# Key-tile maxima in two halves of four heads, the interleaved loop from sweep unit 58 instead of 64, result rows turned right behind the last values

**Profile.** The page is one execution under the profiler, slowest core; times in us unless marked ns, Lnnn a source line. Parts: engine busy times, 40 slices in busy tenths (PEclk is TensorE's granted clock), DMA queues, the critical chain, the costliest instruction groups (busy, mean ns, idle before and its releaser), DMA issues. The chain is left out here.

```text
span 1936.7 us, 49733 instructions; the slowest of 8 cores (1924.9 to 1936.7 us)
## 1 busy us (share of the span) xinstructions
PE 1772.3 (92%) x19589; PEld 707.8 (37%) x19589; DVE 1747.2 (90%) x2871; ACT 1648.7 (85%) x3196; POOL 1233.9 (64%) x1862
## 2 busy tenths in 40 slices
PE   4348689999999999999999999999999999999997
PEld 3113123333333343334333333333333433334334
DVE  5876989999999999999999989999999999999913
ACT  3114119999999999999999979999999999999995
POOL 6223857667776777667776757677766777677700
PEclk9558558999999999999999989999999999999999
DMA  9995596444344444444365774443444434444231
GB/s 300 329 332 156 120 158 143 118 126 119 103 128 120 118 123 118 118 123 124 102 144 140 126 149 133 115 123 107 124 127 120 111 112 133 115 120 119 79 99 27
DMA packets 247721, 261.49 MB, mean 135 GB/s; under 512 B 97022, under 2 KB 220535, under 8 KB 243775
## 3 DMA queue, kind: packets, MB, share of 16 engines
q1 hardware_dynamic: 228453, 251.16, 47.0%
q10 hardware_dynamic: 19034, 7.16, 2.2%
HBM read 249.92 MB, written 8.33 MB: 133 GB/s over the span
## 5 line engine op out<-in xcount | busy, mean ns | idle before, releaser
L694 DVE CUSTOM_DVE_ANT_0 swept<-X,adj_row 128x1024 f16<-128x1024 f32 x1248 | 1461.9, 1221 | 45.0 <-PE X L727 37.7
L1152 ACT ACTIVATE prob<-S 128x512 f32<-128x512 f32 x2704 | 1403.3, 594 | 26.4 <-PE S L1229 14.6
L1249 PE MATMUL O<-prob,v_pad 128*32 128x256 f32 x10816 | 866.5, 392 | 19.3 <-ACT o_sb L1180 19.3
L1229 PE MATMUL S<-q_blk,k_res 60*128 60x256 f16 x5408 | 866.1, 274 | 17.5 <-ACT S L1166 6.7
L727 PE MATMUL X<-mk,mq 40*128 40x512 f16 x2496 | 769.8, 395 | 18.4 <-DVE m_part L694 15.2
L653 POOL TENSOR_TENSOR sums<-sums 128x512 f32<-128x512 f32 (+4 forms) x520 | 315.7, 607 | 353.6 <-DVE sums L691 318.8
L727 PEld LDWEIGHTS X<-mk,mq 40*128 40x128 f16 x2496 | 229.1, 94 | 550.7 <-DVE m_part L694 355.4
L655 POOL TENSOR_SCALAR sums<-sums 128x512 f32<-128x512 f32 (+4 forms) x520 | 364.3, 701 | 45.5
L1229 PEld LDWEIGHTS S<-q_blk,k_res 60*128 60x128 f16 x5408 | 308.2, 95 | 140.9 <-ACT prob L1152 97.5
L1249 PEld LDWEIGHTS O<-prob,v_pad 128*32 128x32 f32 x10816 | 213.6, 108 | 310.8 <-issue 283.5
L658 POOL TENSOR_TENSOR sums<-sums 128x512 f32<-128x512 f32 (+3 forms) x416 | 288.9, 695 | 34.8
(11 more groups left out here) (108 smaller groups left out, 473.6 us busy)
## 6 DMA issues: line engine op xcount, KB each, us to landing
adj_key<-in_adj_keys SPq DMA_DIRECT2D x338, 256.0 KB, 4.0
adj_row<-in_adj SPq DMA_DIRECT2D x156, 512.0 KB, 4.1
row<-in_adj_own SPq DMA_DIRECT2D x26, 1664.0 KB, 11.8
adj_end<-in_adj SPq DMA_DIRECT2D x52, 128.0 KB, 2.2
mq<-q_planes SPq DMA_DIRECT2D x49, 64.0 KB
out_planes<-o_sb SPq DMA_DIRECT2D x192, 9.0 KB
q_blk<-q_planes SPq DMA_DIRECT2D x78, 32.0 KB
k_res<-k_planes SPq DMA_DIRECT2D x15, 128.0 KB
```

Of the source, the lines that this page charges most:

```text
L694: nc.vector.tensor_tensor_reduce(out=swept[u % 2][:], in0=X[u % 2][:], in1=adj_row[gi % 3][:].rearrange("p (a b) -> p a b", a=2), scale=1. ...
L1152: nc.scalar.activation(prob[born(j, d // 4) % QR][:, d % 4, :], S[b][:], ACT.Exp, scale=2.0).then_inc(s_e[b], 1)
L1229: done = nc.tensor.matmul(S[b][:, t * QB:(t + 1) * QB], k_res[base:base + KR, d // 2, (2 * s + t) * P:(2 * s + t + 1) * P], q_blk[n % 2][b ...
L1249: done = nc.tensor.matmul(O[32 * d:32 * d + 32, 0:QB], v_pad[:, 2 * s + t, 4 * q + d, :], prob[born(j, q) % QR][:, d, t * QB:(t + 1) * QB] ...
```

**Timings so far.**

| What | us |
|---|---|
| median time of 3 runs | 1934.93 |
| the profiled execution, span of its slowest core | 1936.7 |
| spans of the eight cores | 1924.9 to 1936.7 |
| busy TensorE, VectorE, ScalarE, GpSimd | 1772.3, 1747.2, 1648.7, 1233.9 |
| VectorE, ScalarE and TensorE busy in the 400 us from 600 to 1000 | 392.5, 394.3, 394.4 |
| the same from 1000 to 1400 | 383.1, 384.2, 389.7 |
| last sweep ahead of the loop starts, first one in the loop starts | 277.24, 285.74 |
| four steps at the end, from one bias copy to the next (1897.64 to 1901.91) | 4.27 |
| last copy out of `O`, last addition of result rows | 1914.70, 1934.44 |

**Computes.**

```python
h = jnp.maximum(_layernorm(x, axis=-1), 0.0)
# second layer; n = 3327, d = 128, h = 8
q = (x @ Wq.T).reshape(d, n, h)
k = (x @ Wk.T).reshape(d, n, h)
v = (x @ Wv.T).reshape(d, n, h)
a = jnp.einsum('dnh,dmh->dnm', q, k) * d ** -0.5
a = a + spatial_encoding + edge_encoding      # both are adj
a = jax.nn.softmax(a, axis=2)
out = jnp.einsum('dnm,dmh->dnh', a, v).reshape(n, h * d)
return out @ Wo.T
```

**Change tried.** The maxima of a query tile are reduced, split, turned, stored and loaded in two halves of four heads each, the first half at units 44 to 53 of its own 52-unit tile and the second at units 53 to 59; TensorE waits for the second half only at the fifth head. `LEAD` goes from 64 to 58, and the score rows of an extra head move 2 to 5 units forward with it. Ahead of the loop ScalarE's queue no longer loads the second piece of the values (five heads); it issues the stores of planes and values earlier, and SyncE's queue loads all eight heads in the first eight steps of the loop. At the end tiles 2 and 3 are read back during the last steps, all four tiles are turned and multiplied right behind the last values in the same block, and the 32 rows in which the last stores matter are loaded afterwards, computed again and written over. Half of the last stores go out on ScalarE's queue. The core of the diff:

```diff
-    XB, XG, ENDS = 52, NT // 2, 4
+    XB, XG, ENDS = 52, NT // 2, 3
...
-    LEAD = 64
+    LEAD = 58
...
-    CLOSED, TURNED, STORED, LOADED = 1, 3, 4, 7
+    HH = GH // 2
+    CLOSED, TURNED, STORED, LOADED = (44, 52 + 1), (49, 52 + 3), (50, 52 + 4), (53, 52 + 7)
...
+                            if w == 128 and u % XB == CLOSED[0] - 2:
+                                max_planes(pool, x, 0)
...
+            def max_reduce(dve, x, half):
+
+                heads = slice(HH * half, HH * (half + 1))
+                dve.wait_ge(s_t, XB * x + (XB if half else CLOSED[0]))
+                dve.wait_ge(s_lr, 4 * x + 3 + half)
+                nc.vector.tensor_reduce(m_full[half][:], m_part[x % 2][:].rearrange("p (t d) k -> p t d k", t=2)[:, :, heads, :], AX.X, ALU.max).then_inc(s_mr[half], 1)
+
+            def max_turn(dve, x, half):
+
+                dve.wait_ge(s_mp[half], x + 1)
+                dve.wait_ge(s_st[half], x * 64 + 64)
+                nc.vector.transpose(m_tr[half][:], m_pln[half][:].rearrange("p a d t -> p (a d t)")).then_inc(s_tr[half], 1)
...
+            def close_maxima(dve, u):
+
+                for half in range(2):
+                    x, at = divmod(u - CLOSED[half], XB)
+                    if 0 <= x < NX and at == 0:
+                        max_reduce(dve, x, half)
+                    x, at = divmod(u - TURNED[half], XB)
+                    if 0 <= x < NX and at == 0:
+                        max_turn(dve, x, half)
...
                                                    accum_out=m_part[x % 2][:, GH * t + d, c:c + 1]).then_inc(s_t, 1)
-                if x and v == CLOSED:
-                    max_reduce(dve, x - 1)
-                if x and v == TURNED:
-                    max_turn(dve, x - 1)
+                close_maxima(dve, u)
...
-                XU, XV, XP, QN = 16, 27, 45, LEAD - 18
+                XU, XV, XP, QN = 14, 25, 40, LEAD - 18
...
                         if i == 4:
-                            act.wait_ge(s_vz, 6)
-                        if i >= 4:
-                            group_values(act, 0, 1, range(2 * (i - 4), min(5, 2 * (i - 3))))
-                    store_last(act)
-                    store_planes(act, NW - 2)
-                    store_values(act, NW - 2)
+                            store_last(act)
+                            store_planes(act, NW - 2)
+                        if i == 5:
+                            store_values(act, NW - 2)
...
+                def load_fixed(eng, i):
+                    eng.dma_start(fix_in[SEG * i:SEG * (i + 1), :, :], bass.AP(oh_t, (FIRST_ROW + i) * P, [[SEG_STEP * P, SEG], [GP, H + 1], [1, P]])).then_inc(s_fin, 16)
...
+                        def load_late(t):
+
+                            if t == EARLY:
+                                wait(sp, s_xs, 16)
+                                for par in range(2):
+                                    wait(sp, s_os[par], 128 * ((NG * NBL - par) // 2))
+                            sp.dma_start(oh_in[t - EARLY][:], oh_rows[t * TE:(t + 1) * TE + 1, :, :]).then_inc(s_again[t - EARLY], 16)
...
+                        def store_rows():
+                            for t in range(NE):
+                                wait(sp, s_add, t + 1)
+                                sp.dma_start(out[t * TE:(t + 1) * TE, :], res[:, t, :]).then_inc(s_out, 16)
...
+                        def take_maxima(n, half):
+                            wait(sp, s_st[half], 64 * (n + 1) + 64)
+                            if n >= 2:
+                                fills_done(JB * (n - 1) - 1)
+                            if n:
+                                wait(sp, s_mx[half], 64 * n)
+                            load_maxima(n, half)
...
                             if p == STEPS - 4 * JB:
                                 early_loads()
+                            if p == STEPS - 4 * JB + AFTER + 7:
+                                load_late(EARLY)
...
+                                    take_maxima(n, 0)
+                            for n in range(p // (4 * JB), p // (4 * JB) + 4):
+                                if n < NG * NBL and p == step_of[XB * n + LOADED[1]]:
+                                    take_maxima(n, 1)
...
                             max_loads(sp, u)
-                            if u == XB + LOADED:
...
+                                wait(sp, s_t, u - 2)
+                            if u == 12:
+                                max_keys(sp, 0, 2)
+                            if u == 18:
+                                max_queries(sp, 0, 1, 1)
+                            if u == LOADED[0]:
+                                take_maxima(0, 0)
...
-                            if 1 <= p < 4:
-                                group_values(sp, 0, 1, [p + 4])
+                            if p < GH:
+                                group_values(sp, 0, 1, [p])
...
+                        wait(sp, s_fx, 16)
                         for par in range(2):
                             wait(sp, s_os[par], 64 * NG * NBL)
+                        for i in range(FR):
+                            load_fixed(sp, i)
+                        store_rows()
+                        wait(sp, s_out, 16 * NE)
+                        wait(sp, s_fadd, 1)
+                        sp.dma_start(bass.AP(out.tensor, FIRST_ROW * F, [[F, FO], [SEG_STEP * F, SEG], [1, F]]), fix_res[:]).then_inc(s_out, 16)
...
                     @block.scalar
                     def _(act):
@@ -1180,6 +1281,18 @@
...
+                        def normalise(t):
+                            if t < EARLY:
...
+
+                        def combine(t):
+                            for j in range(2):
+                                heads = slice(4 * j, 4 * j + 4)
+                                if t == 0:
+                                    dve.wait_ge(s_tr4, j + 1)
+                                    nc.vector.tensor_scalar(oh_part[0][:, heads, :], turned_heads(0, j)[:, :, 0:TE], give[:, 0:1], None, ALU.mult).then_inc(s_pt, 1)
+                                    dve.wait_ge(s_pt, j + 1)
+                                else:
+                                    dve.wait_ge(s_tp, 2 * (t - 1) + j + 1)
+                                if t >= 2 and j == 0:
+                                    dve.wait_ge(s_prod, t - 1)
+                                nc.vector.scalar_tensor_tensor(oh_T[t % 2][:, heads, :], turned_heads(t, j)[:, :, 1:TE + 1], give[:, 1:2],
+                                                               oh_part[t % 2][:, heads, :], ALU.mult, ALU.add).then_inc(s_sel4, 1)
+
+                        def add_rows(t):
+                            dve.wait_ge(s_prod, t + 1)
+                            nc.vector.tensor_tensor(res[:, t, :], x1s[:, t, :], X[1][0:TE, t % 2, 0:F], ALU.add).then_inc(s_add, 1)
+
...
                             nc.vector.tensor_copy(*bias_ready(dve, j)).then_inc(s_b[j % 3], 1)
-                            t, turn = divmod(j - (JOBS - 8), 4)
-                            if 0 <= t < EARLY and turn == 0:
-                                dve.wait_ge(s_early, 16 * (2 * EARLY + 3))
...
+                            nc.vector.tensor_tensor(fix_in[:, heads, :], fix_in[:, heads, :], fix_rec[:].unsqueeze(1).to_broadcast((SEG * FR, 4, P)), ALU.mult).then_inc(s_fno, 1)
+                        add_rows(NE - 2)
+                        add_rows(NE - 1)
+                        for j in range(2):
+                            heads = slice(4 * j, 4 * j + 4)
+                            dve.wait_ge(s_fpart, j + 1)
+                            nc.vector.scalar_tensor_tensor(fix_T[:, heads, :], fix_turned(j)[:, :, SEG:SEG * FR], give[:, 1:2],
+                                                           fix_part[:, heads, :], ALU.mult, ALU.add).then_inc(s_fsel, 1)
+                        dve.wait_ge(s_fprod, 1)
+                        dve.wait_ge(s_fx, 16)
...
 
                     @block.tensor
                     def _(pe):
@@ -1216,7 +1373,7 @@
                             if d == 0:
...
                                         if 2 * s == r0:
@@ -1224,6 +1381,8 @@
                                 pe.wait_ge(s_b[b], j // 3 + 1)
...
                                                         start=first, stop=True, skip_group_check=True)
                             done.then_inc(s_pv, count)
+
+                        def turn_rows(t):
+
...
+                                pe.wait_ge(s_eyes, 2)
+                                pe.wait_ge(s_t, UNITS)
+                                pe.wait_ge(s_div, 2 * NE)
+                            for j in range(2):
+                                if t == 1:
+                                    pe.wait_ge(s_e[j], 8 * ((JOBS - j + 2) // 3))
+                                if t >= 2:
+                                    pe.wait_ge(s_sel4, 2 * (t - 2) + j + 1)
+                                for a in range(4):
```

(120 more changed lines are left out.)

194 lines of the change are left out of this document (75 added, 119 removed).

**After the run.** The kernel now needs 1.8% more time.

The changed kernel took a median of 1967.68 us over 4 runs (1963.73 to 1983.02), against 1934.74 us before: a ratio of 1.0184, 95% interval 1.0129 to 1.0239. The forecast was 1924.5 us, faster by 0.5%. The profiled execution has a span of 1964.5 us on its slowest core and 1941.2 us on its fastest; before they were 1936.7 and 1924.9 us.

What follows compares the result with a forecast made beforehand. Engines over 98% busy were taken to bound the loop, leaving gains only at its ends: 11.5 - 0.8 (six more steps with a unit beside them) - 2 - 4 + 5.5 = 10.2 us, so 1924.7; predicted 1924.5 us, between 1916 and 1931.5.

Steps and rivals of the forecast that it cites:

- no engine has room: In the loop VectorE, ScalarE and TensorE are each over 98% busy, so its rate stays and only the two ends can win.
- strongest way to the other side: In the loop, halves get too little time; TensorE waits 0.6 us at each of 26 blocks, 1939 us; slower had chance 0.05.
- the start of the loop: Ahead of the loop, stores land in time and six fewer sweeps precede it; first bias at 272.5 us, 11.5 us earlier.
- the value loads moved to SyncE's queue: In the loop's first 18 steps, sixteen value loads on SyncE's queue hold up other loads, costing perhaps 2 us.
- 4 us for VectorE's additional reductions and turns: In the loop, reducing and turning twice per tile adds 0.25 us a tile, 25 times, of which 4 us show.
- the end: From the copy out of O to the span's end, 16.5 us in place of 22, saving 5.5 us.

**Why the prediction was wrong.**

The loop falls into blocks of 52 steps, one for each query tile of a group, with a copy out of `O` at the end of each. An undisturbed block takes 62.07 us before and after; "over the norm" means longer than that.

**The main cause.** Beginning the loop six units earlier left the second half of each tile's maxima nine sweep units from its turn on VectorE to its use, and its way through HBM takes too long for that. In the profiled execution of the changed kernel the slowest core's TensorE waited 29.0 us for loads of maxima, 23.8 of them for second halves, and ran at half clock behind the longer waits. The 25 blocks from the first to the last copy out of `O` took 33.3 us more than before (1579.7 for 1546.4, median core). In the changed kernel with the loop begun at unit 64 again they took 1552.1 us, so 27.6 of the 33.3 us went away by that alone; its time was 1.0007 times that of the kernel before (0.9981 to 1.0033), in place of 1.0184. And the kernel before, with its whole maxima held back until the issue of their loads ended 8.4 us after the turn and nothing else changed, took 1.0142 times (1.0120 to 1.0165).

**The step that failed: that no engine has room, so that the loop's rate stays and the change can win only at its two ends.** A rate set by engines that are 98% busy says what the loop cannot gain, not what it can lose. The sum had no term for a transfer that lands late. The forecast did name this mechanism as its strongest way to the other side, but at 0.6 us a block, and gave slower a chance of 5%. (By its own terms, 15.6 us for 26 waits and 6 for VectorE in place of 4, that case comes to 1942 us and not to 1939.) Measured in ordinary blocks it is indeed 0.6 us (12.3 us over 20 on the median core). What it missed are the blocks in which SyncE's queue has other things to do. The three at the change of groups rose by 12 us, about half of it through the shorter lead (18.6 us over the norm; 12.5 with the loop from 64; 6.4 before). The last one beside sweeps rose by 8.6 us: there eight loads for the result tiles stood between the stores and the loads, and TensorE waited 7.0 us.

**Nine units were not the nine units of before.** In the kernel before the whole maxima also have nine units, 55 to 64. The issue of their loads ends 5.52 us after the turn (median of 200). With them held until it ended 8.4 us after the turn, TensorE waited 1.0 us in a block, and held until 10.8 us, 3.3 us (medians); so an estimate of what they have to spare is 1.9 us. The prediction had no time for the way of a half. The second half is slower than the whole was, 8.07 us in place of 5.52: its four stores of half the size occupied the queue for 2.4 us instead of 1.75, the loads began 2.1 us after that instead of 1.1, and the stores began 0.5 us later, on a queue that had twice as many of them.

**Wrong size: the start of the loop.** Forecast was a first bias 11.5 us earlier, through stores that land in time and six sweeps fewer; measured 13.4 us (282.7 to 269.3). But on all eight cores the first scores then waited 4.3 to 6.0 us for the first half's maxima, which the forecast had not, and the first scores came only 9.9 us earlier (283.5 to 273.6). On the slowest core this half was turned at 256.99 us, its stores were issued from 260.34 and its loads from 270.94.

**Wrong size: the value loads moved to SyncE's queue.** Forecast was a loss of 2 us. With the loop from 64, where no scores wait for maxima at the start, the first block lost 6.8 us, with one sweep idle for its adjacency rows for up to 7.9 us; that these were queued behind the value loads is read from the queue's order and not tested by itself. In the change the first block lost 7.7 us; 3.9 of that are the later first scores, and the rest lies near 320 us, where loads of adjacency rows and keys come late.

**Wrong: 4 us for VectorE's additional reductions and turns.** They are 0.32 us a tile (0.89 for 0.57), more than the 0.25 supposed, and cost nothing: blocks with halves and no late load take 62.07 us as before.

**Right: the end.** Forecast was 16.5 us from the last copy out of `O` to the end of the span in place of 22 (the terms named for it add up to 16); measured 16.8. That gain is real and stands in each run with the new end at full clock.

**Put together:** 13.4 - 7.7 - 33.3 + 4.7 us is a loss of 22.9 us for the median core. The slowest cores of the two profiled executions, 1936.7 and 1964.5 us, lie 27.8 us apart, and the timed medians 33: late landings vary from core to core (the 20 ordinary blocks were 9 to 24 us over the norm), and the slowest core sets the time.

**What stays open.** Why the smaller stores take the queue longer each (0.58 for 0.43 us) and land later was not isolated. The three blocks at the change of groups are 6 us slower also with the loop from 64. There the last keys' load makes TensorE wait 1.9 to 2.4 us, and a load of adjacency rows makes a sweep wait 4.8 to 5.7 us (three cores read); neither was run alone.

**What to carry to other kernels.**

Before you shorten a lead or a prefetch distance, measure the whole way that it covers, from producer to use, with its spread and in the busiest stretch of its queue, and compare that with what is left. Halves of a transfer are not twice as quick: here four stores of half the size held the queue for 2.4 us where four whole ones took 1.75, and the last half came later than the whole did. In a loop where every engine is 98% busy, late data costs its wait and, behind the longer waits, a stretch at half of TensorE's clock as well (a block lost 6.1 us for a wait of 3.3).

**What the runs showed of the hardware.**

- The clock behind a wait of TensorE: with waits of 1.0 us in nearly every block (median) it stayed full in 148 of 160 ordinary blocks (the eight value products behind one of 1.14 us took 0.64 us) and was half for a while in the other 12. In the changed kernel a wait of 1.57 us was followed by 0.50 of the clock over the next 4 us (1.08 us for the same products), one of 1.24 us on another core also by half clock, and one of 1.74 us on a third by full clock. With waits of about 3.3 us a block lost 6.1 us, and in the kernel with whole maxima and the loop from 58, with waits of about 5 us or more, 7 to 10 us.
- A store of the maxima with 2 KB occupied SyncE's queue for 0.58 us and landed 2.5 us after its issue; one with 4 KB took 0.43 us and landed after 1.5 us (medians of 208 and 104).
- To place a load later in SyncE's program by two sweep units delayed it by 0.2 us only, since the queue runs ahead and stops at the semaphore of the store.
